# Issuing the scores of two units, then turning the probabilities of both, on TensorE

**Trace summary.** How to read it: one execution, slowest core, us unless ns; L and a number is a source line. 1 busy time by engine, 2 the same in 40 slices (tenths; PEclk the granted TensorE clock), 3 DMA queues, 4 the chain that set the end, 5 groups by cost and what they waited for, 6 DMA issues and landing times.

```text
span 323.5 us, 5704 instructions; the slowest of 8 cores (320.6 to 323.5 us)
## 1 busy us (share of the span) xinstructions
PE 279.1 (86%) x2083; PEld 205.7 (64%) x2083; DVE 182.8 (57%) x463; ACT 180.4 (56%) x437; POOL 27.5 (8%) x46
## 2 busy tenths in 40 slices
PE   0687969998989999998999799689778999879985
PEld 0567947876667777775967486565444555666653
DVE  0454786562466777675243756787486776253512
ACT  0434656571247666664361344479528888748672
POOL 5000092000300000000010010000000000000300
PEclk9997997997999999999999999979997999989999
DMA  6993000000000000000000000000000000000000
GB/s 145 294 349 149 3 1 0 2 2 0 0 2 1 0 2 1 2 0 3 2 0 0 0 2 0 1 2 0 3 1 0 2 2 3 0 2 0 3 2 16
DMA packets 2477, 8.06 MB, mean 25 GB/s; under 512 B 721, under 2 KB 1458, under 8 KB 2066
## 3 DMA queue, kind: packets, MB, share of 16 engines
q1 hardware_dynamic: 2450, 7.70, 7.9%
HBM read 7.57 MB, written 0.13 MB: 24 GB/s over the span
## 4 chain that ended last, share of the span: by engine, by line
PE 62%; DVE 15%; ACT 12%; issue 5%; DMA 3%; POOL 1%; SPq 0%; DVEq 0%; POOLq 0%; ACTq 0%
PE heads_out L1034 8%; PE turned L532 7%; ACT query_masks L1110 4%; PE scores L549 3%; PE scores L490 3%; PE chain_bank L617 3%; PE scores L491 3%; PE scores L492 3%; PE turned L933 3%; DMA values<-fold_dram 3%; DVE nmax L1926 2%; PE scores L912 2%; ACT probs_t L1403 2%; PE chain_bank L532 2%; PE heads_out L532 2%
## 5 line engine op out<-in xcount | busy, mean ns | idle before, releaser
L1926 DVE TENSOR_REDUCE nmax<-scores 128x1 f32<-128x512 f32 (+1 forms) x96 | 65.1, 684 | 13.3 <-PE scores L912 8.1
L1383 ACT ACTIVATE probs<-scores,nmax 128x256 f32<-128x256 f32 (+1 forms) x64 | 36.6, 578 | 6.4 <-DVE nmax L1926 6.4
L549 PE MATMUL scores<-wv_hi 128*128 128x512 f32 x141 | 38.5, 409 | 0.0
L532 PE MATMUL turned<-first,probs 128*128 128x128 f32 x192 | 29.1, 274 | 0.7 <-ACT probs L1383 0.7
L549 PEld LDWEIGHTS scores<-wv_hi 128*128 128x128 f32 x141 | 25.5, 191 | 5.1 <-issue 0.7
L1403 ACT ACTIVATE probs_t<-turned 128x512 f32<-128x512 f32 x48 | 26.5, 596 | 3.5 <-PE turned L933 2.5
L1034 PE MATMUL heads_out<-probs_t,values 128*64 128x256 f32 x192 | 25.6, 403 | 2.3 <-issue 2.3
L532 PEld LDWEIGHTS turned<-first,probs 128*128 128x128 f32 x192 | 23.1, 140 | 5.8 <-ACT probs L1383 1.7
L1110 ACT ACTIVATE query_masks<-scores 32x128 fp32r<-32x128 f32 x64 | 17.1, 268 | 10.0 <-PE scores L532 9.5
L1965 DVE TENSOR_TENSOR out_t<-heads_out,scale_t 128x256 f32<-128x256 f32 x16 | 6.8, 425 | 26.8 <-ACT scale_t L1110 26.8
L1110 ACT ACTIVATE scale_t<-heads_out 128x256 f32<-128x256 f32 x16 | 6.2, 385 | 25.7 <-PE heads_out L532 25.7
(11 more groups left out here) (304 smaller groups left out, 586.8 us busy)
## 6 DMA issues: line engine op xcount, KB each, us to landing
kept<-kept_dram SPq DMA_DIRECT2D x1, 1536.0 KB, 23.3
values<-fold_dram SPq DMA_DIRECT2D x1, 1024.0 KB, 9.1
kept<-kept_dram SPq DMA_DIRECT2D x1, 1024.0 KB, 18.8
rows<-rows_dram SPq DMA_DIRECT2D x1, 960.0 KB, 15.4
keys<-fold_dram SPq DMA_DIRECT2D x1, 896.0 KB, 17.0
keys<-late_dram SPq DMA_DIRECT2D x1, 528.0 KB, 14.3
values<-wv_dram SPq DMA_DIRECT2D x1, 512.0 KB, 10.6
late<-late_dram SPq DMA_DIRECT2D x1, 384.0 KB, 19.4
```

The costliest lines, as they stand in the source:

```text
L532: return nc.tensor.transpose(out, in_, ident)
L549: nc.tensor.matmul(SC[2][:, :], split["wv1"][0][:, 0:128], split["wv1"][0][:, 512:1024], start=True, stop=True)
L1383: last = nc.scalar.activation(out, src, ACT.Exp, bias=nmax[:, h * QB + qb:h * QB + qb + 1], accum_out=sums[:, qb, h:h + 1])
L1926: nc.vector.tensor_reduce(nmax[:, at:at + width], src, AX.X, ALU.max, negate=True).then_inc(sem["attention_max"], 1)
```

**Timings so far.**

| what | value |
|---|---|
| time, median of 3 runs | 324.57 us (324.08 to 325.39) |
| the profiled execution's own time | 325.23 us |
| its span on the slowest core | 323.5 us |
| spans of the 8 cores | 320.6 to 323.5 us |
| busy: PE (TensorE's products) | 279.1 us (86%) |
| busy: DVE (VectorE) | 182.8 us (57%) |
| busy: ACT (ScalarE) | 180.4 us (56%) |
| chain that ended last: PE, DVE, ACT | 62%, 15%, 12% |

**Computes.**

```python
def _attention(x, ctx, wq, wk, wv, wo, bo):       # HEADS = 16, D_HEAD = 64
    q = (x @ wq).reshape(B, S, HEADS, D_HEAD).transpose(0, 2, 1, 3)
    k = (ctx @ wk).reshape(B, T, HEADS, D_HEAD).transpose(0, 2, 1, 3)
    v = (ctx @ wv).reshape(B, T, HEADS, D_HEAD).transpose(0, 2, 1, 3)
    attn = jax.nn.softmax(jnp.einsum('bhid,bhjd->bhij', q, k) * SCALE, axis=-1)
    out = jnp.einsum('bhij,bhjd->bhid', attn, v)
    return out.transpose(0, 2, 1, 3).reshape(B, S, INNER) @ wo + bo
...
h = h + _attention(_layer_norm(h, ln1_g, ln1_b), _layer_norm(h, ln1_g, ln1_b), wq1, wk1, wv1, wo1, bo1)
h = h + _attention(_layer_norm(h, ln2_g, ln2_b), context, wq2, wk2, wv2, wo2, bo2)
```

**Change tried.** Only TensorE's order changes, in the two attentions of the kind called turned, self0 and cross0. At each even unit the scores of the two units after the pair are issued one after the other, then the probabilities of both units of the pair are turned, then heads_out follows where a group ends. Of two queries_m products in a pair (self0) the first goes ahead of the turns and the second to the end; a single one (cross0) goes to the end. Odd units issue nothing more. The programs of the other engines stay as they are.

```diff
                 for u in range(ph.units):
-                    if u + 2 < ph.units:
-                        scores(ph, u + 2)
-                    turn_probs(ph, u)
-                    if next_t(ph, u):
-                        queries_times_m(ph, next_t(ph, u))
-                    g = ph.ends_group(u)
-                    if g is not None:
-                        head_outputs(ph, g)
+                    if u % 2 == 0:
+                        ahead = [next_t(ph, v) for v in (u, u + 1) if next_t(ph, v)]
+                        for v in (u + 2, u + 3):
+                            if v < ph.units:
+                                scores(ph, v)
+                        if len(ahead) == 2:
+                            queries_times_m(ph, ahead.pop(0))
+                        for v in (u, u + 1):
+                            turn_probs(ph, v)
+                        if ph.ends_group(u) is not None:
+                            head_outputs(ph, ph.ends_group(u))
+                        for h in ahead:
+                            queries_times_m(ph, h)
+                    elif ph.ends_group(u) is not None:
+                        head_outputs(ph, ph.ends_group(u))
                     yield
```

**Estimate beforehand.** The prediction took TensorE to bound the kernel where the change acts. It summed 324.6 + 3.8 (fold pairs) + 5.2 (early pairs) + 1.5 (cross-attention) - 1.0 (saving) = 334 us, range 327 to 341.

**Outcome.** Run time went up by 7.9%.

The changed kernel is slower: the ratio to the kernel before is 1.079, with a 95% interval of 1.0739 to 1.0841, which at 324.84 us before is about 350.5 us. Its four executions took 349.96, 351.93, 356.99 and 371.25 us; the last two ran with cores at a lower clock than the rest and are left out of the ratio. The profiled execution took 351.93 us, its slowest core 350.2 us.

What follows compares the result with a forecast made beforehand.

Steps and rivals of the forecast that it cites:

- the early pairs: Self-attention, four earlier pairs with no fold, or the audio steps, ahead of the second scores: 1.3 us waiting each, 5.2 us.
- the cross-attention: Cross-attention: second scores wait for a bank the exponential frees; 0.2 us for each of seven groups, 1.5 us.
- Fold pairs: Self-attention, two pairs with a fold ahead of the second scores: TensorE waits 1.9 us for t_lo in each, 3.8 us.
- The saving of about 1 us: Both attentions: pairing the turns means fewer changes between scores and turns, saving about 1 us in all, an estimate.
- The strongest way to the other side: Early pairs' waits merge with TensorE's idle time beside audio steps, t_lo comes early enough: 323 us; faster by over 0.5%, 0.08.

**Why the prediction was wrong.**

The forecast was slower, 334 us, and it is slower, by about 25.7 us instead of 9.4. The main cause is the one the prediction named: in the self-attention the second scores of each pair stand on TensorE directly behind the first, while VectorE makes the t_lo they need (the low part of the head's queries times folded weights) in its old order, behind its part of a fold or of the audio work, a maximum and a copy. TensorE waited 13.2 us ahead of these scores, where it had not waited before; with t_lo made a pair earlier, in four slots instead of two, those waits fell to 3.1 us. What failed is the price. The step that failed most is that the sum had no term for TensorE's clock behind the new waits; two of its terms, the early pairs and the cross-attention, were too small as well.

- Fold pairs (a fold of the next weights stands ahead of the scores). The prediction took 1.9 us of waiting for each of two pairs from the old order's times. They measured 1.88 and 1.89 us. This step was right. The t_lo read there belonged to a product issued behind the fold, while the new order issues it ahead; the figure holds since VectorE's chain behind the fold takes as long in both, 2.63 us before and 2.64 us after from the fold's end to the end of t_lo.
- Early pairs. Four pairs at 1.3 us each, 5.2 us, was an estimate and too small: they waited 1.77, 2.87, 2.63 and 1.89 us, and one more 0.31, 9.5 us in all. Audio work stands ahead of t_lo there (0.86 + 0.38 + 0.17 us on VectorE in the pair of the longest wait). Against it, queries_m, the product that t_hi and t_lo are split from, waited for t_lo 1.9 us in the stage instead of 4.2, 2.3 us less, so the net miss is 2.0 us.
- Clock. Each wait was counted at its own length. Behind the waits TensorE ran at 1.2 GHz, in one stretch for 11.0 us. With the long waits filled by products that nobody reads, the cores were granted the full clock from 30 to 88 us and the stage took 65.7 us instead of 71.5, though the edit brings no data earlier: at least 5.8 us of the stage's 71.5 is the clock, and the fillers overshot some waits, so it is rather more. Not all of it is new, as the kernel before has some of the lower clock there too. Its trace had shown the price already, behind its own wait of 2.05 us for t_lo (busy by stretch, kernel before):

```profile
49.40:52.60 3.20, 3.20 (x15) 2.06 (x16) 1.03 (x4) 0.77 (x2) 1.24 (x4) 0.50 0.00 0
```

- Cross-attention. 1.5 us was forecast, 4.6 us measured, and the kernel with the pairs there alone takes about 329.3 us, 4.4 us more than before. The mechanism was right, the second scores wait for the exponential that frees their bank; but it strikes at nearly every pair (15 waits of weight loads, 6.2 us) and not only at the seven groups at 0.2 us.
- The saving of about 1 us from fewer changes between scores and turns doesn't show in any stage.
- The strongest way to the other side, 323 us with the early waits merging into idle time, did not happen: only 2.3 us of such idle time was given back.

The releaser that the profile names for TensorE's wait is a trap here. It puts 11.0 of 13.2 us down to the exponential, yet putting t_hi and t_lo ahead of the exponential and the maximum, which makes that exponential later, cut the waits to 8.5 us and the stage from 71.5 to 63.6 us. Moving queries_m earlier on TensorE instead left the score waits at 12.6 us and made the kernel slower, 360.93 us.

The Trainium skill, "PSUM — Partial Sum Buffer", section "Engine vs sequencer instructions", says that the queues of ScalarE and VectorE are strictly first in, first out. The trace agrees: in the pair with the longest wait t_hi was ready at 47.29 us, and t_lo began only at 49.07, behind the audio statistics, a maximum and a copy that stand ahead of it in VectorE's program.

What stays open is how the self-attention's loss divides exactly. On the slowest cores the stage grew by 20.5 us (52.0 to 72.5), and the waits by 12.7 us: 13.2 us ahead of the scores, less 2.3 us given back at queries_m, and 1.5 us more at the last turns and 0.3 us at heads_out. The other 7.8 us are by estimate what the lower clock adds, since no product was added; no run separates this from the clock that the kernel before had lost already. That the last pairs, where the lower clock lasted longest, would be mended by new orders on ScalarE and VectorE was not tried.

**What to carry to other kernels.**

Reordering one engine moves its deadlines; the engines that feed it keep their old order, so for each moved instruction look up when its last operand arrives in the trace before, and what in the feeder's own program stands ahead of it. A step between two uses of a resource (here heads_out and a turn between two scores) may be what hides the feeders' time. Where TensorE gains waits of 2 us, add what the trace shows its clock to do behind such a wait.

**What the runs showed that was not expected.**

- A wait's length alone does not tell whether the clock falls behind it. It was 0.50 or 0.51 behind waits of 1.77, 1.88 and 2.87 us (at 40.58, 74.65 and 50.80 us), while behind waits of 1.89 and 2.63 us products ran at full pace (eight products of heads_out in 1.08 us at 67.59 and at 60.62).
- The lower clock can come a stage later and on some cores only: with the long waits of the self-attention filled, four cores ran late in the cross-attention at a mean of 0.66 over 10 us, which made that stage 2.1 to 2.4 us longer there, in one execution of one program. By stages and by cores the effect of the filling was clear (65.4 to 66.3 us against 70.9 to 72.5), by the time of the slowest core it was not.
- A single bank passes a late reader's delay on: with more slots for t_lo the scores no longer waited for it (0.2 us in one wait), and queries_m waited 9.8 us instead.
